# The four indirect DMAs of a batch's entries, issued singly over the next iteration of GpSimd, with all queues of the iteration ordered anew

## The edit

GpSimd no longer issues the four indirect DMAs of batch b-1 back to back at the end of iteration b. They are issued in iteration b+1, the first at its start and the others one at a time between its other operations; the loop of GpSimd has its own unrolling for this, and the records of batch B-4 are still written with four in a row behind the last full iteration. The order of the parts is changed on all five engines as well. Of TensorE's and VectorE's lists only the heads are shown.

```diff
@@ -488,24 +488,24 @@
                              ).then_inc(wd_in[j], 16)
 
             def iteration(b, p, h, c, t, s, f, n):
-                if c:
-                    store_stream(b - 1)
                 if n:
                     load_pieces(b + 3, h + 1 + p, 1 - p)
                 if c:
-                    store_normed(b - 1, 1 - p)
+                    store_stream(b - 1)
                 if f and (not isinstance(b, int) or b + 4 < B):
                     load_next(b + 4, p)
                 if f:
                     store_pieces(b + 2, h + 1, p)
                     stack_rows(b + 2, p)
                     stack_k_hi(b + 2, p)
-                    stack_k_lo(b + 2, p)
                 if s and f:
                     stack_max(b + 1, 1 - p)
                 if f:
+                    stack_k_lo(b + 2, p)
                     stack_q_hi(b + 2, p)
                     stack_q_lo(b + 2, p)
+                if c:
+                    store_normed(b - 1, 1 - p)
 
             def first_fronts():
                 stack_rows(0, 0)
@@ -660,18 +660,24 @@
                 pool.wait_ge(ln3_var, c + 1)
                 nc.gpsimd.tensor_tensor(rstd3[:], var_eps3[:], half_neg[:], ALU.pow).then_inc(ln3_rstd, 1)
 
-            def scatter(c, p, u):
-
+            def scatter_part(p, i):
+                nc.gpsimd.indirect_dma_start(
+                    out=entries, out_offset=bass.IndirectOffsetOnAxis(ap=pos_i[:, p, i:i + 1], axis=0),
+                    in_=entry[:, p, i], in_offset=None).then_inc(scattered[p], 16)
+
+            def scatter_first(c, p, u):
 
                 pool.wait_ge(scattered[1 - p], 64 * u + (FILL if p == 0 else 0))
                 pool.sem_inc(entry_free, 1)
                 pool.wait_ge(entry_sb, 2 * c + 2)
                 pool.wait_ge(pos_sb, c + 1)
                 pool.sem_inc(pool_passed, 1)
-                for i in range(NT * TOPK):
-                    nc.gpsimd.indirect_dma_start(
-                        out=entries, out_offset=bass.IndirectOffsetOnAxis(ap=pos_i[:, p, i:i + 1], axis=0),
-                        in_=entry[:, p, i], in_offset=None).then_inc(scattered[p], 16)
+                scatter_part(p, 0)
+
+            def scatter(c, p, u):
+                scatter_first(c, p, u)
+                for i in range(1, NT * TOPK):
+                    scatter_part(p, i)
 
             def rest(src, halves, ready, lo, n):
 
@@ -698,28 +704,33 @@
                                                 w_halves[:, i, 0, c:c + LOCKED], ALU.subtract)
                 o.then_inc(piece_split, 1)
 
-            def iteration(b, p, h, c, t, s, f, n):
-                if f:
+            def iteration(b, p, h, c, t, s, f, n, parted):
+                if parted:
+                    scatter_first(b - 2, p, h + p - 1)
+                if f:
+                    ctx_rest(b + 2)
                     xn_rest(b + 2)
                 if c:
                     out_rest(b - 1)
-                if f:
-                    ctx_rest(b + 2)
+                if parted:
+                    scatter_part(p, 1)
+                if f:
                     split_lo(b + 2, 0)
+                if c:
+                    rsqrt_tail(b - 1)
+                if parted:
+                    scatter_part(p, 2)
+                if f:
+                    split_lo(b + 2, 1)
+                    split_lo(b + 2, 2)
+                    rsqrt_norm2(b + 2)
+                if parted:
+                    scatter_part(p, 3)
+                if f:
+                    xn2_rest(b + 2)
                 if n:
                     rsqrt_norm1(b + 3)
-                if c:
-                    rsqrt_tail(b - 1)
-                if f:
-                    split_lo(b + 2, 1)
-                if n:
                     f_norm1(b + 3, 1 - p)
-                if f:
-                    split_lo(b + 2, 2)
-                    rsqrt_norm2(b + 2)
-                    xn2_rest(b + 2)
-                if c:
-                    scatter(b - 1, 1 - p, h)
 
             FILL = 16
             pool.wait_ge(fill_step, 3)
@@ -744,7 +755,17 @@
                 rsqrt_norm1(2)
                 f_norm1(2, 0)
 
-            attention_loop(pool, first_fronts, iteration)
+            first_fronts()
+            iteration(0, 0, 0, False, True, True, True, True, False)
+            iteration(1, 1, 0, True, True, True, True, True, False)
+            iteration(2, 0, 1, True, True, True, True, True, True)
+            with pool.Fori(0, 4) as i:
+                iteration(2 * i + 3, 1, i + 1, True, True, True, True, True, True)
+                iteration(2 * i + 4, 0, i + 2, True, True, True, True, True, True)
+            iteration(11, 1, 5, True, True, True, True, True, True)
+            iteration(12, 0, 6, True, True, True, True, True, True)
+            iteration(13, 1, 6, True, True, True, True, False, True)
+            scatter(B - 4, 0, B // 2 - 2)
 
 
             def gather(s, j):
@@ -942,27 +963,28 @@
                     f_xnt(b + 2)
                 if t:
                     h_exp(b, 0, 0)
+                    h_exp(b, 0, 1)
                 if c:
                     t_ont(b - 1)
-                if t:
-                    h_exp(b, 0, 1)
-                if f:
+                if f:
+                    f_k(b + 2, 1 - p, h + p + 1)
+                if t:
+                    h_exp(b, 1, 0)
+                if f:
+                    f_q1(b + 2)
                     split_hi(b + 2, 0, p, h + 2)
-                    f_q1(b + 2)
-                if t:
-                    h_exp(b, 1, 0)
+                if t:
                     h_exp(b, 1, 1)
                 if f:
-                    f_k(b + 2, 1 - p, h + p + 1)
                     split_hi(b + 2, 1, p, h + 2)
                 if t:
                     h_exp(b, 2, 0)
                 if f:
                     f_probs(b + 2)
+                if t:
+                    h_exp(b, 2, 1)
+                if f:
...
@@ -1389,84 +1411,78 @@
                 t_pos_i(c, p)
 
             def iteration(b, p, h, c, t, s, f, n):
+                if c:
+                    t_recip(b - 1, 0, tail)
+                    t_divide(b - 1, 0, tail)
+                    t_recip(b - 1, 1, s_ring[1])
+                    t_divide(b - 1, 1, s_ring[1])
                 if n:
                     f_stats1(b + 3, 1 - p, h + 1 + p)
-                if c:
-                    t_recip(b - 1, 0, tail)
-                    t_recip(b - 1, 1, s_ring[1])
+                if f:
+                    f_k(b + 2)
+                if s:
+                    h_max(b + 1, 0, 2)
+                if c:
+                    t_add(b - 1)
+                if s:
+                    h_max(b + 1, 2, 3)
+                if c:
+                    t_stats3(b - 1)
+                if f:
+                    f_scores(b + 2)
+                if c:
+                    t_aggr3(b - 1)
+                    t_var3(b - 1)
+                if f:
+                    f_row_max(b + 2)
+                if s:
+                    h_max(b + 1, 3, 5)
+                if c:
...
                     h_max(b + 1, 12, 14)
                 if c:
                     t_rank(b - 1)
+                    t_gates(b - 1, 1 - p)
                     t_pick(b - 1)
-                    t_gates(b - 1, 1 - p)
+                if s:
+                    h_max(b + 1, 14, 16)
+                if c:
                     t_rows(b - 1, 1 - p)
                     t_pos(b - 1)
+                if f:
+                    f_q(b + 2)
+                if c:
+                    t_next_row(b - 1)
                     t_pos_i(b - 1, 1 - p)
-                    t_next_row(b - 1)
-                if s:
-                    h_max(b + 1, 14, 16)
-                if f:
-                    f_q(b + 2)
             nc.vector.memset(row_const[:, 0], MASK_Q)
             nc.vector.memset(row_const[:, 1], MAX_K)
...
@@ -1999,114 +2017,121 @@
 
             def iteration(b, p, h, c, t, s, f, n):
                 q = 1 - p
+                if f:
+                    f_ctxt(b + 2, p, h + 1)
                 if c:
                     t_half(b - 1, q, 0, tail)
-                if f:
-                    f_ctxt(b + 2, p, h + 1)
-                if c:
                     t_half(b - 1, q, 1, s_ring[1])
                 if f:
                     f_xnt(b + 2)
-                    f_k(b + 2)
                 if t:
                     pe.wait_ge(max_stacked[p], 16 * h + 16)
                     h_scores_t(b, p, 0, 0)
+                if f:
+                    f_k(b + 2)
+                if t:
+                    h_scores_t(b, p, 0, 1)
                 if c:
                     t_ont(b - 1)
-                if t:
-                    h_scores_t(b, p, 0, 1)
                 if f:
                     f_q1(b + 2)
+                    f_k_rest(b + 2)
                 if t:
                     h_scores_t(b, p, 1, 0)
                 if f:
                     f_q1_rest(b + 2)
                 if c:
```

(167 more changed lines are left out.)

## The program it belongs to

```python
x = x + self_attn(layernorm(x), W_qk, W_v, slope)            # causal, 1 head, ALiBi
x = x + cross_attn(layernorm(x), ctx, ctx, mask, wq, wk, wv, wfc)  # 16 heads of 16
x = x + moe_ffn(layernorm(x), w_gate, w_gate_up, w_down)

def moe_ffn(x, w_gate, w_gate_up, w_down):                   # E=8 experts, K=2, F=1024
    gate_probs = softmax(x @ w_gate)
    topk_vals, topk_idx = top_k(gate_probs, K)
    masked = sum(one_hot(topk_idx, E) * topk_vals[..., None], axis=-2)
    gate_probs = masked / max(sum(masked, -1, keepdims=True), 1e-9)
    g, u = split(einsum('bsd,edh->ebsh', x, w_gate_up), 2, axis=-1)
    expert_out = einsum('ebsf,efd->ebsd', silu(g) * u, w_down)
    return einsum('bse,ebsd->bsd', gate_probs, expert_out)
```

## The kernel as it stood

| | before |
|---|---|
| median of 3 runs | 1165.88 us (1165.52 to 1169.61) |
| profiled execution: own time / span | 1172.95 us / 1171.2 us |
| mean granted TensorE clock | 0.965 of full speed |
| PE busy | 1076.9 us (92% of the span) |
| DVE / ACT / POOL busy | 657.2 / 657.7 / 522.8 us |
| chain that ended last: PE | 82% |
| chain that ended last: another core or an unknown queue | 4% |
| expert stage, 620 to 1171 us: PE busy | 537.81 of 551.00 us |

### Profiler output for the unedited kernel

The page is one execution under the profiler, slowest core; times in us unless marked ns, Lnnn a source line. Parts: engine busy times, 40 slices in busy tenths (PEclk is TensorE's granted clock), DMA queues, the critical chain, the costliest instruction groups (busy, mean ns, idle before and its releaser), DMA issues.

```text
span 1171.2 us, 37008 instructions
## 1 busy us (share of the span) xinstructions
PE 1076.9 (92%) x12828; PEld 911.1 (78%) x12828; DVE 657.2 (56%) x2156; ACT 657.7 (56%) x1446; POOL 522.8 (45%) x565
## 2 busy tenths in 40 slices
PE   5799889898989998977998999999999999999996
PEld 4566666666667666643788999999999999999996
DVE  6667666666777666664455444444444444444443
ACT  7488877777778887855443344443444434443442
POOL 6556666566666667523225232322433232332322
PEclk9899989999999899998999999999999999999998
DMA  7745534444554544228512244239222121228321
GB/s 227 229 152 171 162 119 153 137 151 154 171 171 157 158 151 130 93 83 256 240 38 34 38 137 141 31 113 376 36 36 31 32 31 31 36 35 293 85 36 19
DMA packets 91671, 142.76 MB, mean 122 GB/s; under 512 B 20960, under 2 KB 69536, under 8 KB 88288
## 3 DMA queue, kind: packets, MB, share of 16 engines
q1 hardware_dynamic: 75790, 122.95, 31.6%
q0 software_dynamic: 15808, 19.09, 9.8%
q10 hardware_dynamic: 18, 0.01, 0.0%
HBM read 268.13 MB, written 43.47 MB: 266 GB/s over the span
## 4 chain that ended last, share of the span: by engine, by line
PE 82%; DVE 4%; another core or an unknown queue 4%; ACT 3%; issue 2%; DMA 1%; POOL 1%; SPq 1%; ACTq 0%; DVEq 0%; POOLq 0%
PE front L2174 16%; PE t_ring L2174 16%; PE pv L2192 8%; PE s_ring L2192 7%; PE pv L1948 6%; PE t_ring L1933 5%; PE front L1780 5%; PE s_ring L1915 5%; PE front L1789 3%; PE s_ring L1767 2%; PE tail L1767 2%; PE tail L1789 2%; PE front L1767 1%; PE front L1853 1%
## 5 line engine op out<-in xcount | busy, mean ns | idle before, releaser
L766 POOL DMA_INDIRECT out<-y_sb,place_i x71 | 111.9, 1576 | 322.8 <-DVE y_sb L1676 128.2
L1207 DVE TENSOR_REDUCE nmax<-s_ring 128x2 f32<-128x512 f32 x256 | 170.5, 684 | 85.5 <-PE s_ring L1915 83.7
L2174 PE MATMUL front<-rows_hi,wgu_sb 128*128 128x128 f16 x2272 | 214.8, 220 | 1.0 <-issue 1.0
L2174 PE MATMUL t_ring<-rows_hi,wgu_sb 128*128 128x128 f16 x2272 | 214.6, 220 | 0.5 <-issue 0.5
L2174 PE MATMUL t_ring<-rows_lo,wgu_sb 128*128 128x128 f16 x1136 | 198.6, 220 | 1.1 <-issue 1.0
L2174 PE MATMUL front<-rows_lo,wgu_sb 128*128 128x128 f16 x1136 | 198.5, 220 | 0.5 <-issue 0.5
L2174 PEld LDWEIGHTS front<-rows_hi,wgu_sb 128*128 128x128 f16 x2272 | 181.0, 98 | 2.9 <-issue 1.3
L2174 PEld LDWEIGHTS t_ring<-rows_hi,wgu_sb 128*128 128x128 f16 x2272 | 181.2, 98 | 2.6 <-issue 0.9
L908 ACT ACTIVATE probs_t<-t_ring,mask_bias 128x512 f32<-128x512 f32 x256 | 169.9, 696 | 22.1 <-PE t_ring L1933 15.8
L1070 ACT ACTIVATE silu_g<-t_ring 128x256 f32<-128x256 f32 x142 | 54.6, 384 | 171.0 <-PE t_ring L2174 164.1
L1070 ACT ACTIVATE silu_g<-front 128x256 f32<-128x256 f32 x142 | 54.3, 383 | 168.8 <-PE front L2174 162.7
(11 more groups left out here) (263 smaller groups left out, 2149.5 us busy)
## 6 DMA issues: line engine op xcount, KB each, us to landing
wgu_sb<-gu_split SPq DMA_DIRECT2D x71, 2048.0 KB
wd_sb<-down_split SPq DMA_DIRECT2D x71, 1024.0 KB
w_piece<-in_w_gu SPq DMA_DIRECT2D x32, 512.0 KB, 5.4
gu_split<-w_halves SPq DMA_DIRECT2D x32, 512.0 KB, 3.8
w_piece<-in_w_down SPq DMA_DIRECT2D x16, 512.0 KB, 6.3
down_split<-w_halves SPq DMA_DIRECT2D x16, 512.0 KB, 4.4
x_in<-in_x SPq DMA_DIRECT2D x16, 256.0 KB, 2.8
ctx_in<-in_ctx SPq DMA_DIRECT2D x16, 256.0 KB, 3.0
```

The lines of the kernel that those rows point to most:

```text
L766: nc.gpsimd.indirect_dma_start(out=out, out_offset=bass.IndirectOffsetOnAxis(ap=place_i[:, j:j + 1], axis=0), in_=y_sb[:, j], in_offset=No ...
L1207: nc.vector.tensor_reduce(nmax[:, n // HJ, :, n % HJ], s_ring[n % 2][:].rearrange("p (r k) -> p r k", r=2), AX.X, ALU.max, negate=True).th ...
L2174: o = nc.tensor.matmul(gu_ring[f][:, part * SLOT:(part + 1) * SLOT], wgu_sb[j][:, w, at:at + P], r[:, j % 2, c], start=(i == 0), stop=(i = ...
```

## Measured

Run time went down by 2.5%.

| | before | after |
|---|---|---|
| median of 10 runs | 1164.96 us (1157.83 to 1170.70) | 1134.88 us (1133.62 to 1138.82) |
| ratio after / before | | 0.9752 (95% interval 0.9724 to 0.9781) |
| span of the profiled execution | 1171.2 us | 1132.3 us |
| mean granted TensorE clock | 0.965 | 0.984 |
| one iteration of the loop, mean of ten | 32.57 us | 29.33 us |

The change makes the kernel 30.1 us faster by the medians. The profiled spans differ by 38.9 us. The profiled execution of before took 1172.95 us, longer than all ten timed runs, so sums of its rows come out some 8 us too large against the medians. Of the 38.9 us, 37.4 lie ahead of the expert stage, whose first matmul starts at 558.9 us in before and at 521.5 us in after.

What follows compares the result with a forecast made beforehand. TensorE was taken to bound the attention iteration, except at starts where GpSimd's burst of indirect DMAs delays reads of its results. Saving 38 us minus 12 us for single DMAs, new orders zero, gave 26 us saved: 1140 us, range 1122 to 1160.

Steps and rivals of the forecast that it cites:

- the burst at the start of the iteration: Attention loop: GpSimd's four indirect DMAs delay ScalarE's read of TensorE's context transposes, so an iteration takes 33.30 instead of 29.60 us.
- The saving at one start: Starts of attention iterations 2 to 13: removing the burst saves 2.8 to 3.7 us each, 34 to 44 us at most.
- The price of the four single DMAs: Inside attention iterations, with little slack: each single DMA costs 0.2 to 0.3 us, about 1 us an iteration, 12 us.
- The new orders, counted as zero: All engines: reordering can win little, since TensorE idles only 1.2 us in the undisturbed iteration; counted as zero.
- The other side: Between scores and exponentials: each single DMA delays TensorE's signals about 0.8 us, new orders cost 0.5 us an iteration; 1173 us; slower: 0.08.

## Afterwards

### Why the prediction was right, and where it was off

**That the burst at the start of the iteration is what costs: right, and the main cause of the outcome.** The prediction read the loss from ScalarE, which read TensorE's transposes late while GpSimd issued four indirect DMAs in a row, and from TensorE, which waited for that read. With those four spread singly and every other order left as it was, the kernel took 1134.31 us; with all the new orders and the four put back in a row, 1166.83 us, part of it because TensorE then waited for GpSimd, whose result came late behind the row. Before took 1165.19 us beside both. The waits that the trace puts on no engine of this core, 64.5 us of two engines in the loop of the kernel before, are gone after the change. GpSimd's own lateness was not the cause in before: TensorE waited 0.3 us for its results over the whole loop.

**The saving at one start, put at 2.8 to 3.7 us, 38 us for twelve: right.** An iteration went from 32.57 us to 29.78 with the spreading alone, 2.8 us less, and to 29.33 with the whole change, 3.24 us less. Twelve times 3.24 is 38.9 us, the difference of the two profiled spans, 1171.2 and 1132.3 us.

**The price of the four single DMAs, put at 12 us: the term that was off.** With the orders of before, an iteration with four single DMAs takes 29.78 us, against the 29.6 us of the one iteration of before that had no burst at its start; with the new orders it takes 29.33. So the four cost some 0.2 us an iteration at most, about 2 us in twelve, where the prediction put 1 us and 12. It argued that the attention loop has too little slack to hide them; in the rows read here a single one went with a read at most about 0.2 us late.

**Why 1140 was near 1134.88 all the same.** This was partly luck: two errors went against each other. The 12 us were not paid, but the 38 us were summed from a profiled execution of before that took 1172.95 us, while its median is 1164.96. Against medians the change brings 30.1 us. The prediction took the saving off the median although its rows belonged to a longer execution; where in that execution the extra 8 us lay is not shown.

**The new orders, counted as zero: right.** They shorten the iteration a little, from 29.78 us with the orders of before to 29.33, but the two kernels' medians are 1134.31 and 1134.88 us, with intervals of the ratios that overlap. The timelines of the two profiled executions show where the gain goes: by the start of the context's transposes the kernel with the new orders is 1.9 us later in iteration 3 (144.47 against 142.53 us) and 2.4 us earlier in iteration 13 (437.79 against 440.20), but it begins the expert stage 2.0 us later (521.5 against 519.5) and ends 2.3 us later.

**The other side, that each single DMA would hold up signals as one of the burst does: wrong.** Read lateness is not shared out evenly over the DMAs. The context was read 0.18 us after its transposes' recorded end with one DMA running over it, 0.85 us with two back to back and 3.58 us with four. Spread in pairs, the kernel took 1150.06 us beside a before of 1170.39, and an iteration 1.13 us more than with single ones.

**It is the place as well as the number.** Four in a row inside the iteration cost nothing measurable either, as long as GpSimd's own next result was not late: 1140.09 us beside a before of 1170.39 us, a ratio level with that of the whole change (0.9736 and 0.9752). With the square root that VectorE waits for left behind the burst and a 2.55 us split, the same kernel took 1167.95 us beside 1165.19. At the iteration's start every engine hangs on one short chain (transposes, their copies, the first projections), so a late read there stops TensorE. Inside, they have work in hand.

**What stays open.** The runs don't tell whether TensorE's transposes end later than recorded or whether their signals arrive late. Not every engine's signals are held up: in before, a result of ScalarE that ended at 117.61 us, while the second DMA of a row ran, had its own DMA issued at 117.64. The Trainium skill, page "Perfetto Trace Analysis", section "Tensor Engine Instruction (MATMUL, LD_WEIGHTS)", says that a matmul's end in the profile is estimated and not observed. That fits this case: by TensorE's rows the transposes ended at 216.54 us in before, and nothing in the trace shows what kept ScalarE from reading them until 220.12. Four plain DMAs in a row at the same place cost time too (1155.37 us), but through the row maxima's DMA landing late, with none of those waits; so what the indirect kind adds was not isolated.

### What to carry to other kernels

Where several engines stop at the same moment and the profile names no engine as the one that released them, look at what GpSimd is issuing just then: here a row of indirect DMAs cost little where others had work in hand and much where all waited on one short chain. Spread such a row one at a time between GpSimd's other operations, or move it to a busy stretch, and see to it that no result another engine waits for stands right behind it. Before summing a saving from a trace, set the profiled execution's own time beside the median of the runs.

### What the runs showed of the hardware that was not expected

- Results of TensorE that its rows end 0.43 to 0.44 us apart were read 1.43 us apart while GpSimd issued indirect DMAs at 1.27 us each, and the last one almost 1 us after the burst had ended (121.58 against 120.64 us).
- One indirect DMA alone did not do this: in after the context's transposes end at 204.20 us, inside a DMA that runs from 204.01 to 205.08, and are read 0.18 us later.
- ScalarE's signal was not late in the same stretch: its result ended at 117.61 us and SyncE issued the DMA of it at 117.64, during the second DMA of the row.
- Behind some 3 us with TensorE nearly idle at the iteration's start its granted clock was 0.54 and 0.60 for the next 4 us. With the burst away and the orders new, the same iteration kept TensorE busy 0.9 us less (28.70 against 29.64 us), besides the idle time itself.
- Four plain DMAs of 128 rows of 8 bytes took GpSimd 2.24 us together, four indirect ones of the same size some 4.9 us; the plain ones lengthened the wait for an unrelated small DMA from 3.6 to 22.1 us over the loop.
